# Side products of a unit gathered behind P2, and B and x loaded ahead of a unit's last quarter of W

## What was changed

On TensorE, B times x and the second inner final of a unit move from between P5 and P4 to between P2 and P6, behind the sums, the transposes and the first inner final. The last pair's transposes of g move from ahead of the last P4 to behind it. ScalarE copies more rows of M ahead of U2 and copies BxT there too; the last copy of g (GT) moves behind the first half of the last rows. In the SyncE program the loads of B and of a unit's x pair move to ahead of R21 of a unit: B and the first pair in unit 3, further pairs in units 4, 5 and 6. VectorE's order stays (only names of windows change there), and so does GpSimd's.

```diff
--- before.py
+++ after.py
@@ -113,7 +113,7 @@
 
 
     finals = [(b, 0) for b in range(NB)] + [(b, 1) for b in range(NB)]
-    window_final = {(5, "end"): 0, (6, "mid"): 1, (6, "end"): 2, (7, "mid"): 3, (7, "end"): 4}
+    window_final = {(5, "second"): 0, (6, "first"): 1, (6, "second"): 2, (7, "first"): 3, (7, "second"): 4}
     INSIDE = len(window_final)
     OUTSIDE = list(range(INSIDE, 2 * NB))
 
@@ -326,17 +326,15 @@
             sp.dma_start(gate_sb[:].rearrange("p k e -> p (k e)"), gate_w).then_inc(gate_landed, DMA)
             sp.dma_start(ids_sb[:], ids.rearrange("(a b) -> a b", a=1).to_broadcast([P, NB])).then_inc(ids_landed, DMA)
             load_W(1, R21)
-            for u in (2, 3):
-                for q in (R11, R12, R22, R21):
+            for u in range(FIRST_FAST, UNITS):
+                for q in (R11, R12, R22):
                     load_W(u, q)
-            sp.dma_start(B_sb[:].rearrange("p a n -> p (a n)"), B).then_inc(B_landed, DMA)
-            for u in range(4, UNITS):
-                load_W(u, R11)
-                if BxT_duo(u - 1) is not None:
+                if u == ROUTE_FROM:
+                    sp.dma_start(B_sb[:].rearrange("p a n -> p (a n)"), B).then_inc(B_landed, DMA)
+                if BxT_duo(u) is not None:
                     for d in range(DUO):
-                        load_x(BxT_duo(u - 1) + d)
-                for q in (R12, R22, R21):
-                    load_W(u, q)
+                        load_x(BxT_duo(u) + d)
+                load_W(u, R21)
             for f in OUTSIDE[:-1]:
                 sp.wait_ge(F_added, 2 * f + 2)
                 store(sp, f)
@@ -469,26 +467,24 @@
             some_rows(0, 0, 8)
             for u in range(FIRST_FAST, UNITS):
                 copy_chain(u, "P1")
-                early = 4 if (u, "mid") in window_final else 2
-                some_rows(u - 1, 0, early)
+                some_rows(u - 1, 0, 2)
                 if g_duo(u) is not None:
                     copy_GT(g_duo(u))
-                store_final(u - 1, "end")
+                store_final(u - 1, "second")
+                early = 6 if g_duo(u) is not None else 4 if BxT_duo(u) is not None else 2
+                some_rows(u - 1, 2, early)
+                if BxT_duo(u) is not None:
+                    copy_BxT(BxT_duo(u))
                 copy_chain(u, "U2")
-                some_rows(u - 1, early, early + 1)
                 if sums_duo(u) is not None:
                     exps(sums_duo(u))
                 copy_chain(u, "P7")
-                some_rows(u - 1, early + 1, early + 2)
                 copy_chain(u, "U4")
-                some_rows(u - 1, early + 2, 6)
-                if BxT_duo(u) is not None:
-                    copy_BxT(BxT_duo(u))
-                store_final(u, "mid")
-                some_rows(u - 1, 6, 8)
+                store_final(u, "first")
+                some_rows(u - 1, early, 8)
+            copy_last_rows(act, nc.scalar.copy, rows_copied, rows_at(LAST - 1), 0, 0)
             copy_GT(LAST_DUO)
-            copy_last_rows(act, nc.scalar.copy, rows_copied, rows_at(LAST - 1), 0, 0)
-            store_final(LAST, "end")
+            store_final(LAST, "second")
             copy_last_rows(act, nc.scalar.copy, rows_copied, rows_at(LAST - 1), 1, 0)
             act.wait_ge(F_added, 2 * OUTSIDE[-1] + 2)
             store(act, OUTSIDE[-1], CB // 2, CB - 1)
@@ -686,13 +682,13 @@
                 sum_T3(u)
                 part_C11(u)
                 sum_T4(u)
-                add_window(u, "mid")
+                add_window(u, "first")
                 if sums_duo(u) is not None:
                     route(sums_duo(u))
                 parts_C22_C12(u)
                 if u < LAST:
                     sum_T1(u + 1)
-                add_window(u, "end")
+                add_window(u, "second")
                 if u < LAST:
                     part_C21(u)
             for ah in range(2):
@@ -909,16 +905,15 @@
                     sums_and_logits(sums_duo(u))
                 if g_duo(u) is not None:
                     g_transposes(g_duo(u))
-                window(u, "mid")
+                window(u, "first")
+                if BxT_duo(u) is not None:
+                    BxT_product(BxT_duo(u))
+                window(u, "second")
                 product_P6(u)
                 product_P7(u)
                 product_P5(u)
-                if BxT_duo(u) is not None:
-                    BxT_product(BxT_duo(u))
-                window(u, "end")
-                if u == LAST:
-                    g_transposes(LAST_DUO)
                 product_P4(u)
+            g_transposes(LAST_DUO)
             for f in OUTSIDE:
                 final(f)
 
```

## The program it belongs to

```python
Bx  = einsum('bni,bri->bnr', x, B[ids])           # x 8x256x1024, rank 16
h   = einsum('bnr,bor->bno', Bx, A[ids])          # low-rank adapter of each batch
logits = einsum('bsh,he->bse', h, gate_w)         # 8 experts, the best 2 are kept
probs  = softmax(top_2(logits))
y   = sum over the 2 experts of probs * (h @ expert_w[e])   # expert_w 8x1024x1024
out = x + y                                       # all float32
```

## The kernel as it stood

| | |
|---|---|
| median of 3 runs | 159.73 us (159.31 to 160.85) |
| profiled execution: time, and its span | 161.06 us, 159.3 us |
| TensorE (PE) busy | 149.3 us, 94% of the span |
| VectorE (DVE), ScalarE (ACT), GpSimd (POOL) busy | 108.3, 78.3, 27.6 us |
| chain that ended last: PE, DMA, DVE | 75%, 15%, 5% |
| DMA moved | 51.85 MB; slices of 4 us at 400 to 430 GB/s mostly, 329 and 49 GB/s from 39.8 to 47.8 us |

### Profiler output for the unedited kernel

The page is one execution under the profiler, slowest core; times in us unless marked ns, Lnnn a source line. Parts: engine busy times, 40 slices in busy tenths (PEclk is TensorE's granted clock), DMA queues, the critical chain, the costliest instruction groups (busy, mean ns, idle before and its releaser), DMA issues.

```text
span 159.3 us, 3193 instructions
## 1 busy us (share of the span) xinstructions
PE 149.3 (94%) x1247; PEld 100.9 (63%) x1247; DVE 108.3 (68%) x217; ACT 78.3 (49%) x102; POOL 27.6 (17%) x47
## 2 busy tenths in 40 slices
PE   6889999999899998499999999999999999999990
PEld 6456666666566654266666756676566767788880
DVE  3021111039959962569987999699976999998781
ACT  3000000993769689105894688096552969920000
POOL 4000000000000850004200640047010121234310
PEclk9999999999999999869999999999999999999999
DMA  4999999999729999999999999999630303368766
GB/s 114 392 422 422 418 371 418 422 426 418 329 49 407 428 422 413 426 428 422 397 407 418 424 397 413 422 420 335 251 136 2 134 2 132 132 257 342 317 276 260
DMA packets 9518, 51.85 MB, mean 325 GB/s; under 512 B 1184, under 2 KB 1824, under 8 KB 4512
## 3 DMA queue, kind: packets, MB, share of 16 engines
q1 hardware_dynamic: 8352, 48.57, 75.3%
q10 hardware_dynamic: 1152, 3.08, 5.1%
HBM read 43.26 MB, written 8.39 MB: 324 GB/s over the span
## 4 chain that ended last, share of the span: by engine, by line
PE 75%; DMA 15%; DVE 5%; SPq 1%; issue 1%; DVEq 0%
PE ps_X L718 18%; PE ps_W L718 16%; DMA W_sb<-W_dram 15%; PE ps_Y L718 9%; PE ps_Z L718 8%; PE ps_F L840 8%; DVE W_sb L618 4%; PE ps_B L795 4%; PE ps_X L840 2%; PE ps_B L840 2%; PE ps_W L840 2%; PE ps_Z L840 2%; PE ps_Y L840 2%; PE ps_L L806 1%; PE ps_B L817 1%; PE ps_L L840 1%
## 5 line engine op out<-in xcount | busy, mean ns | idle before, releaser
L618 DVE TENSOR_TENSOR W_sb<-W_sb 128x2048 f32<-128x2048 f32 x24 | 55.1, 2294 | 10.6 <-PE ps_Z L718 6.8
L431 ACT COPY M_sb<-C_sb 16x1024 f32<-16x1024 f32 x28 | 29.2, 1044 | 0.5
L427 ACT COPY M_sb<-C_sb 32x1024 f32<-32x1024 f32 x28 | 29.2, 1043 | 0.5
L718 PE MATMUL ps_X<-W_sb,A_T 128*64 128x256 f32 x160 | 22.3, 398 | 0.7 <-DMA W_sb<-W_dram 0.5
L718 PE MATMUL ps_X<-W_sb,S 128*64 128x256 f32 x192 | 23.0, 381 | 0.0
L718 PE MATMUL ps_Y<-W_sb,A_T 128*64 128x256 f32 x160 | 21.1, 380 | 0.5 <-DMA W_sb<-W_dram 0.5
L718 PE MATMUL ps_W<-W_sb,A_T 128*64 128x256 f32 x160 | 21.3, 382 | 0.0
L375 POOL COPY B_now<-B_sb 128x128 f32 x8 | 3.6, 451 | 89.3 <-DMA B_sb<-B_dram 49.3
L718 PEld LDWEIGHTS ps_X<-W_sb,S 128*64 128x64 f32 x192 | 13.3, 137 | 7.4 <-issue 0.8
L718 PEld LDWEIGHTS ps_X<-W_sb,A_T 128*64 128x64 f32 x160 | 11.9, 145 | 7.6 <-issue 2.2
L402 POOL COPY M_now<-M_sb 128x512 f32 x16 | 10.7, 679 | 33.6 <-PE ps_F L840 23.2
(11 more groups left out here) (98 smaller groups left out, 151.5 us busy)
## 6 DMA issues: line engine op xcount, KB each, us to landing
W_sb<-W_dram SPq DMA_DIRECT2D x31, 1024.0 KB, 13.0
x_keep<-x_dram SPq DMA_DIRECT2D x8, 1024.0 KB, 12.0
out_dram<-x_keep SPq DMA_DIRECT2D x10, 512.0 KB, 2.9
out_dram<-x_keep ACTq DMA_DIRECT2D x5, 512.0 KB, 3.0
W_sb<-W_dram SPq DMA_DIRECT2D x2, 256.0 KB, 4.2
W_sb<-W_dram SPq DMA_DIRECT2D x1, 512.0 KB, 5.6
B_sb<-B_dram SPq DMA_DIRECT2D x1, 512.0 KB, 5.6
A_T<-A_dram ACTq DMA_DIRECT2D x2, 160.0 KB, 4.4
```

The lines of the kernel that those rows point to most:

```text
L427: part = nc.scalar.copy(*whole_rows_from(1 - odd, u, range(2), j))
L431: part = nc.scalar.copy(*first_rows_from(odd, u, range(2), j))
L618: nc.vector.tensor_tensor(out, a, b, ALU.subtract).then_inc(W_sums, 1)
L718: return nc.tensor.matmul(acc[e * T:(e + 1) * T, 0:N], lhs[:, e:e + FOUR, :].rearrange("p a r -> p (a r)"), W_sb[buffer_of[u, q]][:, k, e, ...
```

## A guess before measuring

TensorE, almost unbroken on the chain from 65.87 us, was taken as the bound, so new waits cost full length: -1 + 3.2 + 3.4 + 1.7 + 2.3 + 1.6 - 0.6 = +10.6, about 170.3; predicted 170.8 us, range 167 to 174.5.

## On the chip

Slower: a run takes 12.6% more time than it did.

| | before | after |
|---|---|---|
| median | 159.56 us (159.31 to 160.85) | 181.97 us (179.62 to 183.88) |
| ratio, 95% interval | | 1.126 (1.118 to 1.135); of the medians 1.140 |
| profiled execution: time, and its span | 161.06 us, 159.3 us | 183.88 us, 182.1 us |
| TensorE busy | 149.3 us | 156.1 us |
| GpSimd busy | 27.6 us | 32.7 us |

The trace of after is of its longest execution, so what is added up from it holds for that one.

A forecast was written before the change was run, and what follows sets the result against it.

The forecast's parts named there:

- The loads: Unit 4: R22 comes some 3.9 us earlier, R21 lands near 69.5 us and holds P2 about 2 us; net gain about 1 us.
- The staging: Units 4, 5 and 6: B times x waits for GpSimd's second B_now, by 3.2, 3.4 and 1.7 us.
- f4 in unit 7: Unit 7: f4 follows f3 in the same banks and waits 2.3 us for f3's addition, behind T4 on VectorE.
- The last copy of g: Behind the last P4: the copy of g follows other ScalarE work, so f6 waits some 1.6 us.
- Slow products behind the pauses: P products behind the new pauses run slower, as after the old one (2.80 against 1.73 us); may add 1 or 2 us.
- The rival: Earlier loads remove the 2.59 us pause and slow products, staging is ready in time: about 156 us; faster by over 1%: 0.03.

## Review

### Why the prediction had the side right and the size wrong

The kernel went from 159.56 to 181.97 us; 170.8 (167 to 174.5) was forecast. The main cause is that the change puts two pieces of work on TensorE before their producers are done: B times x in units 4 to 6, which waits for GpSimd's staging, and the second inner final, which waits for VectorE to empty the banks of the first. With GpSimd's buffers doubled so that it stages one unit ahead the kernel took 172.03 us, with the second finals put back alone 173.29, and with both 160.84 (1.008 times the time before), all the rest of the change still in it.

- *The loads.* Forecast: R22 of unit 4 comes 3.9 us earlier, R21 of unit 4 holds P2 for about 2 us, net gain 1 us. P2 of unit 4 did end 0.8 us earlier (72.18 against 72.96 us), but the pause came one unit sooner: R21 of unit 3, now behind B and 2 MB of x, held P2 for 2.67 us, and that P2 took 3.33 us. The forecast did not price when R21 of unit 3 itself would arrive, and P2 of unit 4, forecast to wait 2 us for its R21, did not wait; that the net gain of 0.8 us came out near the forecast is luck. With the new loads alone the kernel took 160.27 us, 1.002 times the time before: they neither gave nor cost anything that could be measured.
- *The staging.* The mechanism was right: B times x stood behind the sums, and GpSimd starts only there. The waits were forecast at 3.2, 3.4 and 1.7 us and measured 4.20, 3.73 and 3.20. Of the 2.8 us missed, 0.8 are the 0.25 us in each unit from the end of the second B_now copy to the first product, which the forecast left out. The other 2 are the mis-sized term, the length of GpSimd's copies, read from the rows of before as if it were fixed: the first B_now copy took 0.82 us instead of 0.30 in unit 4 and 2.06 instead of 0.78 in unit 6. The length depends on how much of a VectorE subtraction the copy meets: a copy to sums_now took 2.28 us beside T4 and 0.20 us without it, and that B_now copy of unit 6 met T3. With the second finals put back, it met the end of T3 only, took 0.77 us, and the wait of unit 6 was 1.91 us, about the forecast 1.7 plus these 0.25. With T4 held back on VectorE until the staging was done, the waits shrank to 1.59, 1.65 and 1.12 us and the kernel to 175.94. The Trainium skill, "SBUF — State Buffer", section "Who interferes with whom", says that a VectorE instruction with two SBUF inputs contends with a GpSimd instruction that reads SBUF; these subtractions and copies are such a pair, and the trace agrees by the 2.28 and 0.20 us.
- *f4 in unit 7.* Forecast 2.3 us, measured 3.77. The time from f3's end to the end of its addition was taken from the old order. There T1 of the next unit (2.2 us) was hidden under B times x and the second final, between P5 and P4. With these gone, P3 of unit 7 started 1.3 us behind the copy of U4 of unit 6 (134.3 against 133.0 us; 5.2 us before), T1 and an addition were still running, T2 and all behind it started late, and the addition ended 3.6 us after f3; the second finals put back alone took this wait away.
- *The last copy of g.* f6 waited 1.78 us, forecast 1.6: right. With the second finals put back this wait went too, as f4 then covers it.
- *Slow products behind the pauses.* Forecast "1 or 2" us; in the profiled execution, the longest, this step failed most. There the three B times x are 4.1 us longer together than at 1.93 us each, f0, f2 and f4 2.4 us longer than in the trace of before, and P6 of units 4 and 7 0.6 us: 7.1 us. The granted clock in the products right behind these four pauses was 0.50, 0.58, 0.62 and 0.55. With the same waits filled by products of the identity that nothing reads, the kernel took 176.91 us, 5.1 us less by the medians and 3.4 by the ratios (1.105 of the time before against 1.126), and B times x 1.93 us in all three units. The Trainium skill, "TensorE: Matmul & The Clock Gate", section "HAM oscillation — how this bites in real kernels", describes such waits for data that leave the next products at the lower clock; the trace agrees by these clocks. The old pause of 2.59 us had two slow products behind it (2.80 and 2.78 us) and showed the price; the forecast gave it once, for five pauses.

For that execution the account closes to 0.4 us: waits of 4.20 + 3.73 + 3.20 + 3.77 + 1.78 = 16.7 us (12.2 were forecast), 7.1 us of slow products, less 0.8 for the earlier P2 and an estimated 0.6 for fewer returns to the W products (four, at 0.15 us, by the chain of before) make 22.4 us; the spans of the two profiles differ by 22.8.

The rival, that the earlier loads would remove a pause and the staging would be ready in time (about 156 us), failed in both halves: the pause only moved, and the staging was late by 3.2 to 4.2 us.

### What to carry to other kernels

Work that fills a gap between long products also covers the time of its own producers: before moving it, ask for each input when its producer starts, and what now runs beside that producer. Price a new pause of TensorE at its length and, where the trace shows a pause with slow products behind it, at those too, for every pause. If two consumers of the same buffers are put side by side, the second waits for the emptying of the first; either leave work between them or give them banks of their own, which no run here tried.

### What the runs showed of the hardware

- A GpSimd copy of 64x24 elements took 0.20 us with no large VectorE subtraction beside it, and 2.0 to 2.3 us when it started soon after one of 128x2048 elements with both inputs and the output in SBUF (2.28 us); its end then followed that subtraction's by 0.06 or 0.07 us.
- In the kernel after, the four pauses of 3.2 us and more were each followed by products at 0.50 to 0.62 of the clock. Of shorter ones some were and some were not: B times x took 3.58 us behind 1.65 us (T4 held back) but 1.93 us behind 1.91 us (second finals put back), and P2 of unit 3 3.33 us behind 2.67 us (the kernel after) but 1.95 us behind 2.21 us (T4 held back). What decides was not tested.
- The four executions of the kernel after spread from 179.62 to 183.88 us, and their mean granted clock falls as the time rises: 0.971, 0.962, 0.953 and 0.939. With the four long pauses filled the spread was 176.08 to 177.43 us, at 0.987 to 0.995. This fits pauses that leave now more, now fewer products at the lower clock.
